# Recurrent scan with 64x64 blocks of two chunks, spread by GpSimd, and one operation for each state sum

### What does this kernel compute?

```python
def wkv7(r, w, k, v, a, b):            # heads H = 4 of N = 64; Bn = 4 sequences, Tn = 512
    ...
    decay = jnp.exp(w_)
    S0 = jnp.zeros((Bn, H, N, N), dtype=r.dtype)
    def step(S, inp):
        rt, dt, kt, vt, at, bt = inp
        sa = jnp.einsum('bhij,bhj->bhi', S, at)
        S = S * dt[:, :, None, :] + sa[..., None] * bt[:, :, None, :] + vt[..., None] * kt[:, :, None, :]
        y = jnp.einsum('bhij,bhj->bhi', S, rt)
        return (S, y)
    _, ys = jax.lax.scan(step, S0, (r_, decay, k_, v_, a_, b_))
...
y = wkv7(r, w, kk, v, -k, k * a_gate)
...
x = _layernorm(x + _L0_attn_ref(x, ...), axis=-1)     # the recurrent mixer: the stage that the change touches
x = _layernorm(x + _L0_xattn_ref(ctx_1024, x, ctx_1024, ...), axis=-1)
x = _layernorm(x + _L0_ffn_ref(x, ...), axis=-1)      # mixture of experts
x = _layernorm(x + _L1_attn_ref(x, ...), axis=-1)     # state-space mixer
x = _layernorm(x + _L1_xattn_ref(ctx_1024, ctx_1024, x, ...), axis=-1)
x = _layernorm(x + _L1_ffn_ref(x, ...), axis=-1)      # quantised feed-forward
return x
```

### What was edited?

The four chunk matrices of a head, `Ac` (32 columns for each chunk), are multiplied by a 0/1 mask on GpSimd into `A2`, 64 columns wide, in which two neighbouring chunks form a block-diagonal 64x64 matrix. The products of the doubling, the correction and the outputs take two 64-row blocks instead of four 32-row chunks; `PQ` is 64 columns wide. Both heads of a pair write the state product to one bank, and the state sum is one operation on 128 partitions instead of two on 64. The sums into `RT` are two operations instead of four.

```diff
@@ -114,6 +114,7 @@
     m.levelmask = sb("rw_levelmask", [P, 4, P], U32)
     m.reset = sb("rw_reset", [P, D])
     m.bound, m.eye64 = sb("rw_bound", [P, NT, 2]), sb("rw_eye64", [P, 64])
+    m.parity = sb("rw_parity", [P, 2, 32])
     m.masks_in = sem("rw_masks_in")
     m.v, m.g, m.bonus = sb("rw_v", [P, NT, D]), sb("rw_g", [P, NT, D]), sb("rw_bonus", [P, NT, 4])
 
@@ -185,6 +186,7 @@
         "expert_number": np.tile(np.arange(8, dtype=np.float32), (P, NT, 1)),
         "head_mask": (np.arange(P)[:, None] // 16 == np.arange(8)[None]).astype(np.float32),
         "level_masks": np.ascontiguousarray(level.astype(np.uint32)),
+        "parity_mask": np.repeat((np.arange(P)[:, None] // 32 % 2 == np.arange(2)[None]).astype(np.float32)[:, :, None], 32, 2),
         "chunk_reset": np.tile((np.arange(256) % 32 != 0).astype(np.float32), (P, 1)),
         "eye_twice": np.tile(np.eye(64, dtype=np.float32), (2, 1)),
     }
@@ -357,7 +359,7 @@
                 sp.dma_start(m.headsum[:, :], g["head_sum"]).then_inc(m.sums_in, 16)
                 rows(2)
                 rows(3)
-                for dst, src in ((m.levelmask, g["level_masks"]), (m.reset, g["chunk_reset"]),
+                for dst, src in ((m.levelmask, g["level_masks"]), (m.parity, g["parity_mask"]), (m.reset, g["chunk_reset"]),
                                  (m.eye64, g["eye_twice"]), (m.bound, g["carry_bound"])):
                     sp.dma_start(full(dst), src).then_inc(m.masks_in, 16)
 
@@ -689,7 +691,8 @@
         tm = sb("rs_tm", [P, 3, W2])
         vs = sb("rs_vs", [P, W2])
         Ac = [sb(f"rs_Ac{h}", [P, 2, 2, CH]) for h in range(H1)]
-        PQ = [sb(f"rs_PQ{h}", [P, 2, CH]) for h in range(H1)]
+        PQ = [sb(f"rs_PQ{h}", [P, 2, 2 * CH]) for h in range(H1)]
+        A2 = [sb(f"rs_A{h}", [P, 4, 2, CH]) for h in range(H1)]
         X = [sb(f"rs_X{h}", [P, 2, N1]) for h in range(H1)]
         RT = sb("rs_RT", [P, DC, P])
         MT, NN = sb("rs_MT", [P, NCH, DC, N1]), sb("rs_NN", [P, NCH, DC, N1])
@@ -708,7 +711,7 @@
         dve = signal("vector", " ".join(f"ac{h}{l}" for h in heads for l in range(NL)) + " "
                      + " ".join(f"x{h}{k}" for k in range(5) for h in heads) + " rp mt")
         act = signal("scalar", "tm " + each("q") + " ".join(f"n{h}{k}" for k in range(4) for h in heads) + " nn")
-        pool = signal("pool", "vs " + each("xa"))
+        pool = signal("pool", "vs " + each("xa") + each("bd"))
         dvf, acf = signal("vector_f", "cum dif"), signal("scalar_f", "ep em")
         dvc, dvb, pof = signal("vector_c", "clip"), signal("vector_b", "base end"), signal("pool_f", "left right")
         pes, dvs, acs = signal("tensor_s", "s0 s1 s2 s3 y"), signal("vector_s", "s0 s1 s2 s3 carry"), signal("scalar_s", "y")
@@ -749,13 +752,18 @@
 
                 nc.gpsimd.memset(left[:, :, 0, 0:1], 0.0)
                 factors(0)
-                po.wait_ge(m.masks_in, 64)
+                po.wait_ge(m.masks_in, 80)
                 for it in range(0, NT):
                     po.wait_ge(*pe.at("y1", it - 1))
                     nc.gpsimd.tensor_copy(vs[:, :], m.v[:, ds(it, 1), :].rearrange("p o n -> p (o n)")).then_inc(*pool("vs"))
                     po.wait_ge(*act.at("tm", it))
                     for h in heads:
                         nc.gpsimd.tensor_copy(X[h][:, 0, :], tm[:, AT, h * N1:(h + 1) * N1]).then_inc(*pool(f"xa{h}"))
+                    for h in heads:
+                        po.wait_ge(*dve.at(f"ac{h}{LAST}", it))
+                        po.wait_ge(*pe.at("y1", it - 1))
+                        tt(full(A2[h]), Ac[h][:, :, :, :].rearrange("p x y (o t) -> p (x y) o t", o=1).broadcast_to([P, 4, 2, CH]),
+                           m.parity[:, :, :].rearrange("p (o j) t -> p o j t", o=1).broadcast_to([P, 4, 2, CH]), ALU.mult).then_inc(*pool(f"bd{h}"))
                     if it + 1 < NT:
                         factors(it + 1)
 
@@ -788,13 +796,13 @@
                         state_y(it - 1)
                     for h in heads:
                         a.wait_ge(*pe.at(f"q{h}", it))
-                        nc.scalar.activation(PQ[h][:, 1, :], bank[h][:, CH:2 * CH], ACT.Copy)
+                        nc.scalar.activation(PQ[h][:, 1, :], bank[h][:, 2 * CH:4 * CH], ACT.Copy)
                         nc.scalar.activation(X[h][:, 1, :], bank[4 + h][:, N1:P], ACT.Copy).then_inc(*act(f"q{h}"))
                     for k in range(4):
                         for h in heads:
                             n = 2 if k < 3 else 1
                             a.wait_ge(*pe.at(f"n{h}{k}", it))
-                            nc.scalar.activation(PQ[h][:, 0:n, :], bank[h][:, 0:n * CH].rearrange("p (x t) -> p x t", x=n), ACT.Copy).then_inc(*act(f"n{h}{k}"))
+                            nc.scalar.activation(PQ[h][:, 0:n, :], bank[h][:, 0:2 * n * CH].rearrange("p (x t) -> p x t", x=n), ACT.Copy).then_inc(*act(f"n{h}{k}"))
                     a.wait_ge(*dve.at("mt", it))
                     for q in range(NCH):
                         i = nc.scalar.activation(NN[:, q, :, :], bank[q][:, 0:W2].rearrange("p (h x i) -> p h x i", h=DC, x=2)[:, :, 1, :], ACT.Copy)
@@ -811,7 +819,7 @@
             def _(v):
                 begin(v, dve, dvf, dvc, dvb, dvs)
                 stt = nc.vector.scalar_tensor_tensor
-                v.wait_ge(m.masks_in, 64)
+                v.wait_ge(m.masks_in, 80)
                 nc.vector.memset(S[:, 0, :, :], 0.0)
                 nc.vector.memset(zeros[:, :], 0.0)
                 for h in heads:
@@ -850,9 +858,7 @@
                     if q == 0:
                         v.wait_ge(*act.at("nn", it))
                     v.wait_ge(*pes.at(f"s{q}", it))
-                    for po in (0, N1):
-                        i = nc.vector.tensor_tensor(S[po:po + N1, q + 1, :, :], bank[5 + po // N1][po:po + N1, 0:P].rearrange("p (c i) -> p c i", c=DC),
-                                                    NN[po:po + N1, q, :, :], ALU.add)
+                    i = nc.vector.tensor_tensor(S[:, q + 1, :, :], bank[5][:, 0:P].rearrange("p (c i) -> p c i", c=DC), NN[:, q, :, :], ALU.add)
                     i.then_inc(*dvs(f"s{q}"))
 
                 def carry(it):
@@ -883,9 +889,9 @@
                             nc.vector.tensor_tensor(X[h][:, :, :], bank[4 + h][:, 0:P].rearrange("p (x i) -> p x i", x=2), X[h][:, :, :], ALU.add).then_inc(*dve(f"x{h}{k}"))
                     v.wait_ge(*pe.at("rp", it))
                     v.wait_ge(*pes.at("y", it - 1))
-                    for q in range(NCH):
-                        s = slice(CH * q, CH * q + CH)
-                        i = nc.vector.tensor_tensor(RT[:, :, s], bank[4 + q][:, 0:DC * CH].rearrange("p (c n) -> p c n", c=DC), rt_of(it)[:, :, s], ALU.add)
+                    for q in range(NCH // 2):
+                        s = slice(2 * CH * q, 2 * CH * q + 2 * CH)
+                        i = nc.vector.tensor_tensor(RT[:, :, s], bank[4 + q][:, 0:P].rearrange("p (c n) -> p c n", c=DC), rt_of(it)[:, :, s], ALU.add)
                     i.then_inc(*dve("rp"))
                     if following:
                         base_factors(it + 1)
@@ -917,10 +923,14 @@
                 begin(t, pe, pes)
                 W = [X[h][:, 0, :] for h in heads]
                 U = [X[h][:, 1, :] for h in heads]
+                pairs = [slice(2 * CH * q, 2 * CH * q + 2 * CH) for q in range(NCH // 2)]
                 quads = [slice(CH * q, CH * q + CH) for q in range(NCH)]
 
+                def power(h):
+                    return chunks(h, BA)
+
                 def chunks(h, kind):
-                    return Ac[h][:, kind[0], kind[1], :]
+                    return A2[h][:, 2 * kind[0] + kind[1], :, :].rearrange("p x t -> p (x t)")
 
                 half = [(h // 2, N1 * (h % 2)) for h in heads]
 
@@ -931,7 +941,7 @@
                     t.wait_ge(*dvs.at(f"s{q - 1}", it) if q else dvs.at("carry", it - 1))
                     for h in heads:
                         hp, po = half[h]
-                        i = mm(bank[5 + h % 2][po:po + N1, hp * N1:(hp + 1) * N1], MT[po:po + N1, q, hp, :], S[po:po + N1, q, hp, :], start=True, stop=True)
+                        i = mm(bank[5][po:po + N1, hp * N1:(hp + 1) * N1], MT[po:po + N1, q, hp, :], S[po:po + N1, q, hp, :], start=True, stop=True)
                     i.then_inc(*pes(f"s{q}"))
 
                 def state_y(it):
@@ -975,9 +985,10 @@
                     t.wait_ge(*dvs.at(f"s{NCH - 1}", it - 1))
                     for h in heads:
                         t.wait_ge(*dve.at(f"ac{h}{LAST}", it))
-                        for s in quads:
-                            mm(bank[h][s, CH:2 * CH], chunks(h, BA)[s, :], m.ident[s, s], start=True, stop=True)
-                        for s in quads:
+                        t.wait_ge(*pool.at(f"bd{h}", it))
+                        for s in pairs:
+                            mm(bank[h][s, 2 * CH:4 * CH], power(h)[s, :], m.ident[s, s], start=True, stop=True)
```

(17 more changed lines are left out.)

### What does the profiler show before the change?

One profiled execution on the slowest core, in us unless ns is written; L12 is line 12 of the kernel. 1 busy time (PEld: TensorE's weight loads), 2 busy tenths in 40 slices (PEclk: granted clock), 3 DMA queues, 4 the chain that ended last, 5 costly groups with the idle time before them and its releaser, 6 DMA issues. The chain is left out here.

```text
span 3782.1 us, 56991 instructions
## 1 busy us (share of the span) xinstructions
PE 2957.3 (78%) x22735; PEld 1605.9 (42%) x22738; DVE 2887.2 (76%) x3929; ACT 1834.9 (49%) x2899; POOL 1939.7 (51%) x958
## 2 busy tenths in 40 slices
PE   8957777657589649888988889888988899657723
PEld 3446666534367413343433444343434343234412
DVE  3666666566511239999999999999999999986688
ACT  2433323214211137567766777567766677424334
POOL 0023333112300216788888887888888887851100
PEclk9978778768689869999999999999999999888956
DMA  1000000000323243434444444444443444330000
GB/s 48 0 2 4 4 4 5 9 20 0 114 89 121 75 101 123 154 134 166 137 138 139 148 158 148 143 141 137 158 145 135 148 141 145 133 100 27 0 21 23
DMA packets 120451, 344.06 MB, mean 91 GB/s; under 512 B 14731, under 2 KB 45410, under 8 KB 119426
## 3 DMA queue, kind: packets, MB, share of 16 engines
q1 hardware_dynamic: 114306, 331.88, 25.6%
q0 software_dynamic: 3072, 6.00, 0.8%
q10 hardware_dynamic: 2816, 2.62, 0.2%
HBM read 328.18 MB, written 14.68 MB: 91 GB/s over the span
## 5 line engine op out<-in xcount | busy, mean ns | idle before, releaser
L2003 POOL TENSOR_TENSOR mb_h<-mb_h,mb_BC 128x1024 f32<-128x1024 f32 x512 | 1212.0, 2387 | 409.0 <-DVE mb_h L2250 409.0
L2250 DVE TENSOR_TENSOR_SCAN mb_h<-mb_dA,mb_bx 128x1024 f32<-128x1024 f32 x512 | 1170.5, 2286 | 22.9 <-ACT mb_dA L2117 5.2
L2353 PE MATMUL mb_y<-mb_h,ident 128*128 128x512 f32 x2048 | 1000.9, 629 | 216.6 <-POOL mb_h L2003 214.7
L2117 ACT ACTIVATE mb_dA<-mb_delta,mb_A 128x511 f32<-128x511 f32 x1024 | 664.7, 713 | 419.1 <-DVE mb_h L2250 414.1
L2353 PEld LDWEIGHTS mb_y<-mb_h,ident 128*128 128x128 f32 x2048 | 389.7, 199 | 791.9 <-issue 418.0
L2246 DVE TENSOR_TENSOR mb_bx<-mb_du,mb_BC 128x1024 f32<-128x1024 f32 x512 | 630.3, 1231 | 41.6 <-DMA mb_BC<-mamba_BC 5.1
L248 PE MATMUL mb_p<-mb_xT,mb_in_w 128*128 128x512 f32 x512 | 237.0, 607 | 23.4 <-ACT mb_sz L2043 17.5
L248 PE MATMUL mb_p<-mb_upad,mb_convd 128*128 128x512 f32 x512 | 225.0, 592 | 0.8 <-ACT mb_upad L2031 0.8
L1727 DVE TENSOR_TENSOR me_h<-me_s,me_p 128x320 f32<-128x320 f32 x64 | 31.3, 488 | 221.4 <-ACT me_s L1704 221.4
L883 DVE TENSOR_TENSOR rs_X<-rs_p,rs_X 128x128 f32<-128x128 f32 x320 | 89.6, 292 | 110.4 <-PE rs_p L1000 104.1
L1681 POOL DMA_INDIRECT me_y<-expert_results,slot x32 | 30.8, 961 | 259.4 <-DMA expert_results<-me_oe 249.9
(11 more groups left out here) (437 smaller groups left out, 5311.1 us busy)
## 6 DMA issues: line engine op xcount, KB each, us to landing
mb_BC<-mamba_BC SPq DMA_DIRECT2D x256, 1024.0 KB, 5.2
me_W<-in_L_ffn_W SPq DMA_DIRECT2D x24, 1024.0 KB, 9.8
mb_in_w<-in_L_attn_in_proj_w SPq DMA_DIRECT2D x4, 1024.0 KB, 8.3
mb_convd<-in_mamba_taps SPq DMA_DIRECT2D x4, 1024.0 KB, 10.2
expert_rows<-me_zero SPq DMA_DIRECT2D x1, 2560.0 KB, 10.6
x<-in_x SPq DMA_DIRECT2D x4, 512.0 KB, 6.1
me_xe<-expert_rows SPq DMA_DIRECT2D x8, 256.0 KB, 10.7
expert_results<-me_oe ACTq DMA_DIRECT2D x8, 256.0 KB, 7.6
```

The lines of the kernel that those rows point to most:

```text
L2003: tt(hk, hk, buffer(k, it)[:, 1, :, :], ALU.mult).then_inc(*pos(f"hc{k}{part}"))
L2117: i = av(dA[k % 2][:, c, s, 1:], delta[:, it % 2, mc, 1:], ACT.Exp, scale=A[:, MC * layer(it) + mc, n:n + 1])
L2250: nc.vector.tensor_tensor_scan(flat(h[k % NBUF][:, c, :, :]), flat(dA[k % 2][:, c, :, :]), flat(full(bx)), 0.0, ALU.mult, ALU.add).then_in ...
L2353: i = mm(ybank[c][:, :], m.ident[:, :], h[k % NBUF][:, c, s, :], start=False, stop=e == HALF - 1 and s == SU - 1)
```

### How fast was the old version?

| | us |
|---|---|
| time, median of 3 | 3778.55 |
| the profiled execution: its time | 3783.88 |
| the profiled execution: its span | 3782.1 |
| TensorE busy in the span | 2957.3 |
| VectorE busy | 2887.2 |
| GpSimd busy | 1939.7 |

### Did it help?

New time over old: 0.9834, so faster.

| | before | after |
|---|---|---|
| median, us | 3779.70 (3774.86 to 3785.33, 4 runs) | 3726.64 (3711.78 to 3731.12, 4 runs) |
| span of the profiled execution, us | 3782.1 | 3722.9 |
| matmul records of TensorE | 22735 | 18386 |
| TensorE busy, us | 2957.3 | 2960.9 |

The ratio is 0.9834, 95% interval 0.9815 to 0.9852; the two medians of the table give 0.9860, just outside it, so the gain is between 1.4 and 1.9%. The page's row of the instruction queue, after, answers to the earlier trace rows: 34 packets fewer.

What follows compares the result with a forecast made beforehand. TensorE was taken to set the pace, by streaming and idle time without a releaser. Per tile, -4.5 +2.2 -1.0 +0.2 made about -3.1 us, 50 us in all: 3728 us, between 3690 and 3768.

Steps and rivals of the forecast that it cites:

- Its mechanism: In the doubling, TensorE outruns the delivery of its instructions and idles without a releaser, about 2.4 us in each tile.
- +0.2 for copies: ScalarE's wider copies were to cost about 0.2 us a tile.
- All stops gone, -4.5 us a tile: TensorE's idle time without a releaser goes, in the doubling and on the other lines too, 4.5 us a tile.
- One state sum for two, -1.0 us a tile, 16 in all: Levels: one operation of about 0.29 us replaces two of 0.58, four in the VectorE-TensorE chain, saving about 1.0 us a tile.
- Wider powers and transposes, +2.2 us a tile, 35 in all: Powers and transposes move 64 columns instead of 32, adding about 4100 clock cycles, about 2.2 us a tile at mixed clock.
- A better clock, counted as nothing: A busier TensorE should hold its full clock longer; counted as nothing in the sum.
- GpSimd's copies of the chunk matrices into the 64x64 blocks hide: GpSimd's four spreads, about 0.6 us each, follow each head's mask; three are done before TensorE gets to them.
- 152 matmuls of a tile fewer: The change takes away 152 of some 490 matmuls of a tile, half of the doubling's.
- Stops as a matter of how many instructions there are: With 152 matmuls a tile fewer, the stops were counted as gone, also outside the doubling, 4.5 us a tile.

### Why the time fell as forecast, though terms of the sum missed

**The main cause.** In the doubling TensorE used its instructions up faster than they were brought in. A stop is idle time of TensorE for which the trace shows no releaser. Before the change about 250 records (one packet of the instruction queue, 2.92 MB in 178) passed in 3.84 us, 1.55 to 1.69 us of which was a stop. All 34 stops of more than 1 us ended 1.18 to 1.55 us after the end of a packet of that queue. With 64x64 blocks the doubling has half the instructions, 208 records in 3.84 us, and no stop: stops fell from 74.3 to 21.6 us over the scan, those of the doubling from 50.0 to 0.5. The ratio is 0.9834; with the 64x64 blocks alone it is 0.9843, and with the one-operation state sum alone, in the kernel before, 0.9991.

The Trainium skill, "Runtime: NRT & Kernel Launch", section "Instruction fetch mechanics", says that instructions are refilled in 16 KiB blocks of 256 through a queue of the sequencer's own. The trace agrees: 2.92 MB in 178 packets, 250 records from stop to stop. The section calls the crossing of a block mostly hidden. In the doubling before the change, where 48 records of a group went by in 0.345 us between the stops, it was not: 50.0 us over the scan. The measurement decides.

**The evidence for the rate.** Widening the powers' products of the kernel before from 32 to 64 columns, with no instruction more or fewer, cost nothing (0.9992) and took 12.6 us of stops away. The same cycles added to the changed kernel, where there is nothing to fill, lengthened 15 tiles of the scan from 393.7 to 414.4 us (9 to 14 us by the times of the whole kernel). Stops fixed to small products would not have made room.

**Point by point.** The prediction was 3728 us (3690 to 3768), the median 3726.64. Its mechanism held: TensorE outran its instructions. Its sum, -4.5 for the stops, +2.2 for columns, -1.0 for the state sum and +0.2 for copies a tile, was right in the total more than in its terms. By 15 tiles of the traces, TensorE's idle time fell by 4.0 us a tile, against 5.5 forecast for the stops and the state sum together, and its busy time rose by 0.3, against 2.2 for the columns. That is 24 us too much hoped for on one side and 30 us too much feared on the other, over 16 tiles. That the total came within 2 us of the median is luck. Term by term:

- *All stops gone, -4.5 us a tile:* -3.3 (52.7 us over 16 tiles). Those in the products of the levels stayed and grew, from 8.2 to 14.1 us.
- *One state sum for two, -1.0 us a tile, 16 in all:* this step failed. An operation on 128 partitions took 0.286 us for the two that took 0.58, and TensorE's wait for it fell from 13.0 to 3.9 us. But the change of the sum alone, in the kernel before, gave 0.9991, 3 us, and going back to two sums in the changed kernel cost 2 us by the medians and 3 by the ratios, all within the intervals. Stops took most of the saving: with two sums in the changed kernel they were 8.1 us, with one 21.6. A shorter wait in front of a stage that is short of instructions is not all gain.
- *Wider powers and transposes, +2.2 us a tile, 35 in all:* not shown to be wrong. 2560 of the 4100 added clock cycles, added once more to the changed kernel, cost 15 to 21 us in 15 tiles of the traces, which makes 25 to 35 us for all; by the times of the whole kernel, 9 to 14 us, it would be 14 to 23.
- *A better clock, counted as nothing:* this was a term. Over 15 tiles TensorE's busy time rose by 4.4 us only (350.25 to 354.62), as the granted clock rose from 0.80 to 0.83. With levels of 0.5 and 1, that is 180 us at the 1.2 GHz level before and 134 after. An estimate from these rows: 46 us of such work take 23 at the full clock, so the clock gave up to 23 us back. The clock of the changed kernel varies, though: with the state sum undone it was 0.79 over 15 tiles, at the same time of the whole kernel within the interval.
- *GpSimd's copies of the chunk matrices into the 64x64 blocks hide:* nearly. One took 0.74 us rather than 0.6, and TensorE waited for them 4.5 us in all.
- *152 matmuls of a tile fewer:* 136, by the records (4349 fewer over 16 tiles, two for each matmul) and by the queue, 34 packets fewer.
- *Stops as a matter of how many instructions there are,* as the sum took it: too simple. 160 instructions more in each tile of the changed kernel left it at 3726.47 us, and 256 fewer in the levels of the kernel before, by a kernel that leaves out part of the levels' products, gained 0.43% but left 42.2 of 50.0 us of stops in the doubling. With 136 one-column matmuls put back in each tile the doubling had no stops either, but these matmuls slowed the kernel by 14%, so that the supply had time. What fits all of these is the rate within a stage; the rate at which stops begin was not measured.

Of the 55.8 us that 15 tiles became shorter, idle time is 60.2, less 4.4 of busy time. Of the idle time the stops are 48.8 us and the wait for the state sum 8.8. Not separated: how much the clock gave back and how much the columns cost within the 4.4 us, and why the clock was higher.

### What carries over to other kernels?

Where TensorE idles for 1.5 us and more in a dense run of small matmuls and the trace names no releaser, count the records from stop to stop and set them beside the bytes of the instruction queue: near 256 each time, with the packets of that queue ending at one fixed distance before the ends of the stops (here 1.2 to 1.6 us), it is the supply of instructions. Fewer and larger matmuls are then worth having even at more columns, and columns added into the stops can be free: here 17 us of them (2560 cycles a tile at the full clock) went into 50 us of stops at no cost. Spread the saving over the stage that is dense, as instructions saved elsewhere hardly help it, and don't add the gain of a shorter wait in such a stage to the sum.

### What did the runs show of the hardware?

- Eleven matmul records with one moved column, on one 64x64 block and into one PSUM column, were 95 ns apart from start to start, at the 1.2 GHz level; records with 64 columns that go to two blocks were 53 ns apart (0.21 us for four). 136 such one-column matmuls a tile made the kernel 14% slower.
- After the end of a packet of TensorE's instruction queue it took 1.18 to 1.60 us until TensorE went on, in all 151 stops of more than 1 us in ten kernels. In the kernel before, the packets of the scan were 3.3 us apart at the least.
- TensorE shown busy for 583.84 of 600 us with many one-column matmuls had a granted clock of 0.53, almost all at the 1.2 GHz level; before those were added the same scan had 0.83. So a high busy share in the profile did not come with the full clock here.
- A product of 128 columns cut into two of 64 cost nothing that the times can tell (3726.47 against 3726.64 us; by the ratios 0.9843 and 0.9834).
